# Channel mix with folded weights, and six fills a side in the second attention, in a four-stage kernel

## Chip, core and metric

The kernel runs on one core of a Trainium2 chip. Its time is the device time of one execution in microseconds, here the median of three runs. The profile is one further execution; its times count from the first instruction.

## What is computed

Four layers on x, eight batches of 512 tokens and 128 dimensions, each with a norm ahead of it and one behind it, added to x. The middle two are those that the change touches:

```python
# channel mix
x_prev = concatenate([zeros((B, 1, C)), x[:, :-1, :]], axis=1)
xr = mu_r * x + (1.0 - mu_r) * x_prev
xk = mu_k * x + (1.0 - mu_k) * x_prev
r = sigmoid(einsum('btc,dc->btd', xr, W_r))
k = einsum('btc,dc->btd', xk, W_k)
out = r * einsum('btc,dc->btd', square(relu(k)), W_v)

# second attention, 16 heads of 8, causal, with a linear bias
attn = einsum('bhqd,bhkd->bhqk', q, k) / sqrt(hd) + alibi
attn = where(causal, attn, finfo.min)
out = einsum('bhqk,bhkd->bqhd', softmax(attn), v).reshape(Bb, Tt, C) @ Wo + bo
```

The first layer is another attention, the last a mixture of eight experts with a shared one.

## The kernel before

Every engine runs its own straight program, and semaphores alone order the engines. The stages follow one another; within a stage each engine works through turns, one a batch, in a software pipeline. `B` is 8, `NT` 4 tiles of 128 tokens, `on(b)` says that batch b exists.

**Channel mix** (`ffn_turn` on each engine). A turn b normalises batch b, projects batch b - 1 and finishes batch b - 2. VectorE makes `xn`, ScalarE copies its transpose to `xt_pad`, VectorE mixes x with x shifted by one token twice (`shifted` L1103, `mixed` L1109). To multiply at f32's exactness by way of fp32r, each operand is split in a high part (ScalarE) and a low part (`mixed_lo` on GpSimd, `k_act_lo` on VectorE), and `split_mm` (L1286 to L1288) issues three products for each one. GpSimd squares relu (L637) and computes `rstd` and `prstd` (L593). The function `turns` runs the turns 2 to 6 in a loop on the chip (`Fori`).

**Second attention**. A turn has four groups of four heads. A group has eight units a side. The early side computes scores for their maximum, which VectorE reduces (`negmax`, L1167); the late side computes transposed scores with the maximum in them, two groups behind, which ScalarE exponentiates (`pt`, L843). TensorE issues masks (L1516) and scores (L1520) for each unit into a ring of three two-bank units (`unit_ps`, twice, and `score_ps`); a fill waits for the reader of the third fill before it. Other steps stand between the units at places that `plan2` gives: `project` makes the next `ka` or `qa` (L1286, split by VectorE's pass at L1132), `values` multiplies `pt` by v for a group (L1475), `turn_max` transposes the maxima, `turn_values` the outputs, `turn_ao`, `out`, `v`, `turn_x` and the norm steps belong to a batch and stand in the last two groups. VectorE's steps `turn_values`, `project` and `turn_x` run one unit late, behind the next reduction. Turns 1 to 6 are a loop on the chip:

```python
turn(0)
with eng.Fori(1, B - 1) as b:
    turn(b)
turn(B - 1)
turn(B)
```

The whole text of what the diff touches:

Of the kernel before, what the change touches and what calls it, by code (L numbers as in the profile page):

```python
# [20 lines left out]
P = 128  # L21
B = 8
# [27 lines left out]
def build(nc, a, out):  # L50

    with ExitStack() as ctx:
# [42 lines left out]
        turned_hi = sb("turned_hi", [P, 3, P], F32R)  # L95
        turned_lo = sb("turned_lo", [P, 3, P], F32R)
# [75 lines left out]
        with ExitStack() as stack:  # L172
            sb = scope(stack)
            xt_pad = sb("xt_pad", [P, T + 1])
            shifted = sb("shifted", [P, 2, T])
            mixed = sb("mixed", [P, 2, T])
            mixed_hi = sb("mixed_hi", [P, 2, T], F32R)
            mixed_lo = sb("mixed_lo", [P, 2, T], F32R)
            k_relu = sb("k_relu", [P, T])
            k_act = sb("k_act", [P, T])  # L180
            k_act_hi = sb("k_act_hi", [P, T], F32R)
            k_act_lo = sb("k_act_lo", [P, T], F32R)
            gate = sb("gate", [P, NT, P])
            gated = sb("gated", [P, NT, P])
# [15 lines left out]
        with ExitStack() as stack:  # L200
# [30 lines left out]
            "w_lo": [(4, 0), (0, 0), (6, 0), (2 * NE + 1, 0)],  # L231
            "dve_const": [(11, 0), (1, 0), (1, 0), (0, 0)],
# [9 lines left out]
            "proj_hi": [(0, 0), (0, 1), (0, NPROJ), (0, 0)],  # L242
# [15 lines left out]
            "shift_ok": [(0, 0), (0, 2), (0, 0), (0, 0)],  # L258
            "mix_ok": [(0, 0), (0, 2), (0, 0), (0, 0)],
            "mix_hi_ok": [(0, 0), (0, 2), (0, 0), (0, 0)],  # L260
            "mix_lo_ok": [(0, 0), (0, 2), (0, 0), (0, 0)],
            "k_act_ok": [(0, 0), (0, 1), (0, 0), (0, 0)],
            "k_act_hi_ok": [(0, 0), (0, 1), (0, 0), (0, 0)],
            "k_act_lo_ok": [(0, 0), (0, 1), (0, 0), (0, 0)],
# [111 lines left out]
        UNITS2 = 2 * NT  # L376

        def project_bank(b, n):

            return proj_ps[1 if isinstance(b, int) and b == 0 and n == 1 else 0]  # L380

        def early_ps(k):
            return score_units[2 * k % len(score_units)]

        def late_ps(i):
            return score_units[(2 * i + 1) % len(score_units)]

        def early_parts(u):
            return divmod(u, 2)

        def late_parts(u):
            back, pair = divmod(u, 2)
            return NT - 1 - back, 1 - pair
# [6 lines left out]
        def plan2(b):  # L400
# [23 lines left out]
            for i in range(2):  # L424
                put(last, 4 + i, "project", 1, i)
# [1315 lines left out]
```

## Time and profile before

| | us |
|---|---|
| median of three runs | 1772.81 (1771.29 to 1772.89) |
| profiled execution | 1779.97 |
| its span, first to last instruction | 1778.2 |
| first attention | 0 to about 602 |
| channel mix | 602 to 713.7 |
| second attention | 713.7 to 1377.9 |
| experts | 1377.9 to 1778.2 |

PE is TensorE, PEld its weight loads, DVE VectorE, ACT ScalarE, POOL GpSimd. A busy time is the time in which an engine executes. PEclk is the granted clock of TensorE as a share of 2.4 GHz; 0.50 is its lower level, 1.2 GHz. In a timeline the bracket at the end of a row gives the idle time of the engine before it and what released it; "issue" means that the profile shows nothing it waited for.

### The profile page before, as it was taken

Reading aid. Unit: us, or ns where it says so; the run is one execution under the profiler, and the core shown is the slowest. Engines: PE = TensorE matmul, PEld = TensorE weight load, DVE = VectorE, ACT = ScalarE, POOL = GpSimd, SP = SyncE. Lnnn points to the kernel's source line nnn. Section 1 sums busy time; section 2 is a strip of 40 time slices with the busy share of each in tenths; the row PEclk is TensorE's granted clock in tenths of the full one; section 3 lists DMA queues with packets and bytes.
Section 4 is the critical chain, followed back from the end, with each engine's and each line's share of the span. In section 5 each row is a group of like instructions: output and inputs, shape, how many; then the busy total and the mean of one; then the engine's idle time right before and its main releaser. Section 6 shows DMA issues by size and latency. Waiting matters only on the chain.

```text
span 1778.2 us, 33844 instructions
## 1 busy us (share of the span) xinstructions
PE 1559.5 (88%) x11170; PEld 942.4 (53%) x11170; DVE 1081.4 (61%) x2306; ACT 875.5 (49%) x2019; POOL 585.9 (33%) x753
## 2 busy tenths in 40 slices
PE   6899999999988555799898988989897899999997
PEld 3344444444444345455454555555553677777775
DVE  4676766766766688545454455445442666666775
ACT  4666666656665222244343443434443555555553
POOL 2665555655655344000000000000000255555555
PEclk9999999899899655566666676667666899999999
DMA  6100000000000000000000000000000100000000
GB/s 134 21 1 1 1 0 0 0 0 0 0 1 1 18 1 0 2 2 3 2 3 3 2 3 3 2 3 3 2 3 1 46 1 7 6 6 6 6 6 12
DMA packets 40260, 13.87 MB, mean 8 GB/s; under 512 B 23440, under 2 KB 39836, under 8 KB 40148
## 3 DMA queue, kind: packets, MB, share of 16 engines
q1 hardware_dynamic: 40148, 12.27, 3.0%
q8 instruction: 83, 1.36, 0.3%
q14 instruction: 29, 0.24, 0.0%
HBM read 9.64 MB, written 2.10 MB: 7 GB/s over the span
## 4 chain that ended last, share of the span: by engine, by line
PE 36%; issue 13%; POOL 8%; DVE 6%; ACT 3%; DMA 0%; POOLq 0%; SPq 0%; DVEq 0%; ACTq 0%
PE proj_ps L1475 7%; POOL act_lo L672 6%; PE unit_ps L1516 4%; PE proj_ps L1286 3%; PE unit_ps L1520 3%; PE proj_ps L1288 2%; PE proj_ps L1287 2%; PE score_ps L1520 2%; DVE negmax L1167 2%; PE score_ps L1516 2%; ACT pt L843 1%; PE proj_ps L1459 1%; PE proj_ps L1448 1%; PE unit_ps L1286 1%; PE unit_ps L1288 1%
## 5 line engine op out<-in xcount | busy, mean ns | idle before, releaser
L1167 DVE TENSOR_REDUCE negmax<-unit_ps 128x2 f32<-128x256 f32 (+3 forms) x168 | 137.2, 817 | 247.4 <-PE unit_ps L1520 246.8
L610 POOL TENSOR_TENSOR on_diag<-probs,ident 128x256 f32<-128x256 f32 x256 | 186.8, 730 | 213.3 <-ACT probs L734 211.4
L734 ACT ACTIVATE probs<-unit_ps,negmax 128x128 f32<-128x128 f32 (+3 forms) x352 | 183.7, 533 | 80.2 <-DVE negmax L1043 79.0
L672 POOL TENSOR_TENSOR act_lo<-act_s,act_hi 128x512 fp32r<-128x512 f32 x128 | 164.0, 1289 | 143.9 <-ACT act_hi L875 143.6
L593 POOL TENSOR_TENSOR rstd<-var,power 128x4 f32<-128x4 f32 x32 | 34.7, 1083 | 439.3 <-DVE var L925 439.2
L1043 DVE TENSOR_REDUCE negmax<-unit_ps 128x2 f32<-128x256 f32 (+3 forms) x176 | 142.1, 819 | 56.4 <-PE unit_ps L1380 52.0
L843 ACT ACTIVATE pt<-unit_ps 128x256 f32<-128x256 f32 (+3 forms) x176 | 123.7, 704 | 87.3 <-PE unit_ps L1520 85.4
L1516 PE MATMUL unit_ps<-sub_bf 32*128 32x128 bf16 (+3 forms) x2752 | 124.7, 225 | 40.3 <-issue 17.1
L1380 PE MATMUL unit_ps<-k_all,q_all 64*128 64x128 f32 (+3 forms) x704 | 150.8, 507 | 0.0
L1239 DVE TENSOR_TENSOR act_f<-silu,unit_ps 128x512 f32<-128x512 f32 x144 | 97.4, 685 | 74.1 <-ACT silu L891 69.3
L891 ACT ACTIVATE silu<-unit_ps 128x512 f32<-128x512 f32 x144 | 85.2, 597 | 110.6 <-PE unit_ps L1288 103.2
L1475 PE MATMUL proj_ps<-pt,va 128*32 128x512 f32 (+3 forms) x1024 | 133.5, 693 | 2.0 <-issue 2.0
L1516 PEld LDWEIGHTS unit_ps<-sub_bf 32*128 32x128 bf16 x2752 | 88.0, 108 | 88.3 <-issue 57.6
L593 POOL TENSOR_TENSOR prstd<-pvar,power 128x4 f32<-128x4 f32 x32 | 33.4, 1044 | 301.2 <-DVE pvar L925 300.5
L615 POOL TENSOR_TENSOR diag_parts<-on_diag 128x128 f32<-128x128 f32 x256 | 119.2, 465 | 22.9 <-POOL on_diag L610 5.6
L1286 PE MATMUL unit_ps<-xt_hi,e_hi 128*128 128x512 f32 x288 | 116.9, 406 | 1.4 <-DVE wr_lo L1203 1.4
L1288 PE MATMUL unit_ps<-xt_hi,e_lo 128*128 128x512 f32 x288 | 114.4, 397 | 0.0
L1287 PE MATMUL unit_ps<-xt_lo,e_hi 128*128 128x512 f32 x288 | 114.2, 397 | 0.0
L1286 PE MATMUL proj_ps<-xt_hi,w_hi 128*128 128x512 f32 x192 | 96.4, 502 | 15.8 <-DVE xt_lo L948 8.9
L1167 DVE TENSOR_REDUCE negmax<-score_ps 128x2 f32<-128x256 f32 (+3 forms) x88 | 73.4, 834 | 59.4 <-PE score_ps L1520 59.4
L734 ACT ACTIVATE probs<-score_ps,negmax 128x384 f32<-128x384 f32 (+3 forms) x160 | 84.0, 539 | 42.3 <-DVE negmax L1043 42.1
L1043 DVE TENSOR_REDUCE negmax<-score_ps 128x2 f32<-128x768 f32 (+1 forms) x80 | 65.6, 820 | 57.9 <-PE score_ps L1380 57.9
(241 smaller groups left out, 3630.5 us busy)
## 6 DMA issues: line engine op xcount, KB each, us to landing
x<-in_L_attn_x SPq DMA_DIRECT2D x8, 256.0 KB, 4.5
out<-x SPq DMA_DIRECT2D x8, 256.0 KB, 2.3
qa<-negmax_rows SPq DMA_DIRECT2D x64, 8.0 KB
w_raw<-in_L_attn_P_q SPq DMA_DIRECT2D x1, 512.0 KB, 4.9
w_raw<-in_L_attn_P_k SPq DMA_DIRECT2D x1, 512.0 KB, 6.9
w_raw<-in_L_attn_P_v SPq DMA_DIRECT2D x1, 512.0 KB, 7.9
po_raw<-in_L_attn_P_o SPq DMA_DIRECT2D x1, 512.0 KB, 4.4
e_raw<-in_L_ffn_Wg SPq DMA_DIRECT2D x4, 128.0 KB, 2.2
```

What stands on the lines that cost most here:

```text
L610: nc.gpsimd.tensor_tensor(on_diag[:, u % 2], probs[:, u % NU, :, P * t:P * (t + 1)], ident[:].unsqueeze(1).broadcast_to([P, 2, P]), ALU.mu ...
L672: nc.gpsimd.tensor_tensor(act_lo[:, n % NA, i], (act_s if n else act_f)[:, i], act_hi[:, n % NA, i].bitcast(F32), ALU.subtract).then_inc(s ...
L734: nc.scalar.activation(probs[:, u % NU, i, 0:w], score_units[u % NU][:, i, 0:w], ACT.Exp, bias=negmax[:, t, 2 * c + i:2 * c + i + 1], accu ...
L843: nc.scalar.activation(pt[:, late[1] % 2, 2 * pair:2 * pair + 2, j, P * j:T], late_ps(UNITS2 * g + u)[:, :, 0:T - P * j], ACT.Exp).then_in ...
L1043: v.tensor_reduce(negmax[:, t, 2 * c:2 * c + 2], score_units[u % NU][:, :, 0:P * (t + 1)], AX_X, ALU.max, negate=True).then_inc(s["unit_ma ...
L1167: v.tensor_reduce(negmax[:, t, GH * g + 2 * pair:GH * g + 2 * pair + 2], early_ps(k)[:, :, 0:P * (t + 1)], AX_X, ALU.max, negate=True).the ...
L1286: mm(dst, lhs[0], rhs[0], start=start, stop=False, skip_group_check=True)
L1287: mm(dst, lhs[0], rhs[1], start=False, stop=False, skip_group_check=True)
L1288: return mm(dst, lhs[1], rhs[0], start=False, stop=stop, skip_group_check=True)
L1380: ins = mm(score_units[u % NU][:, i, 0:w], q_all[rows, c % 2, P * t:w], k_all[rows, c % 2, 0:w], start=False, stop=True, skip_group_check= ...
L1475: ins = mm(proj_ps[1][SLOT * i:SLOT * (i + 1), P * j:T], va[:, j, GH * n + i], pt[:, n % 2, i, j, P * j:T], start=j == 0, stop=j == NT - 1 ...
L1516: mm(unit[:, i, at + cols.start:at + cols.stop], sub_bf[rows, 0, part], sub_bf[rows, mask, part, cols], start=r == 0, stop=False, skip_gro ...
```

## The change

The program grows straight: `ffn_turns` and `attention_turns` write every turn out, and SyncE's loop for the rows of maxima too. Start-up no longer makes a low part of the channel mix's weights.

*Channel mix.* VectorE multiplies the transposed W_r and W_k by mu and by 1 - mu once (`now_and_last`). TensorE multiplies the plain transposed x and the same tensor one column earlier by these, in f32, and k_act by W_v in f32. The mixing, the casts and the low parts go. `xt_pad`, `k_relu`, `k_act`, `gate` and `gated` have two buffers, and the banks of PSUM alternate by batch.

```diff
-                    split_mm(proj_ps[0][:], (turned_hi[:, W_K], turned_lo[:, W_K]), (mixed_hi[:, 1], mixed_lo[:, 1]),
-                             True, True).then_inc(s["proj"], 1)
+                    mm(k_bank(b - 1)[:], now_and_last[:, K, NOW], xt_now[:, 1:T + 1], start=True, stop=False, skip_group_check=True)
+                    mm(k_bank(b - 1)[:], now_and_last[:, K, LAST], xt_now[:, 0:T], start=False, stop=True,
+                       skip_group_check=True).then_inc(s["proj"], 1)
...
-                        ins = split_mm(proj_ps[1][:, cols], (mixed_hi[:, 0, cols], mixed_lo[:, 0, cols]),
-                                       (turned_hi[:, W_R], turned_lo[:, W_R]), t == 0, t == NT - 1)
+                        for part in (NOW, LAST):
+                            first = P * t + 1 - part
+                            ins = mm(r_bank(b - 1)[:, P * t:P * (t + 1)], xt_now[:, first:first + P], now_and_last[:, R, part],
+                                     start=t == 0 and part == NOW, stop=t == NT - 1 and part == LAST, skip_group_check=True)
...
             def ffn_turn(b):
+                if on(b - 2):
+                    rstds(1, b - 2, "pn", pvar, prstd)
+                if on(b - 1):
+                    pool.wait_ge(s["relu_ok"], level("relu_ok", 1, b - 1, 1))
+                    if on(b - 3):
+                        pool.wait_ge(s["kv"], level("kv", 1, b - 3, 1))
+                    relu = k_relu[:, (b - 1) % 2]
+                    nc.gpsimd.tensor_tensor(k_act[:, (b - 1) % 2], relu, relu, ALU.mult).then_inc(s["k_act_ok"], 1)
                 if on(b + 1):
                     rstds(1, b + 1, "ln", var, rstd)
```

*Second attention.* A fill holds one or two tiles; a group has six fills a side:

```diff
+        EARLY_TILES = ((0, 1), (2,), (3,))
+        LATE_TILES = ((3, 2), (1,), (0,))
+        SLOTS = 2 * len(EARLY_TILES)
...
+            put(last, 0, "turn_x", 1)
             put(last, 1, "turn_max", 0, last - 1)
-            put(last, 2, "out", -1)
-            put(last, 2, "turn_x", 1)
+            put(last, 1, "turn_ao", -1)
+            put(last, 2, "project", 1, 0)
+            put_values(last, 2, 0, 0)
+            put(last, 3, "out", -1)
+            put(last, 4, "project", 1, 1)
             put(last, 4, "post_stats", -1)
-            for i in range(2):
-                put(last, 4 + i, "project", 1, i)
-            put(last, 5, "values", 0, 0)
-            put(last, 6, "post_add", -1)
-            put(last, 6, "turn_values", 0, 0)
+            put(last, 5, "turn_values", 0, 0)
+            put(last, 5, "post_add", -1)
```

In the other groups `project` stands at slots 0 and 4, `values` at 1, `turn_max` at 3, `turn_values` at 5. `v` and `out` go to the bank of the projections. Reductions and exponentials remain one for each tile and pair.

Three places in the order of the instructions. TensorE in a steady turn of the channel mix, before; y_ps takes the product with W_v, the two proj_ps are K and R:

```order
730 L1286 MATMUL y_ps<-turned_hi,k_act_hi 128x128
731 L1287 MATMUL y_ps<-turned_lo,k_act_hi 128x128
732 L1288 MATMUL y_ps<-turned_hi,k_act_lo 128x128
733 L1286 MATMUL proj_ps<-mixed_hi,turned_hi 128x512
734 L1287 MATMUL proj_ps<-mixed_lo,turned_hi 128x512
735 L1288 MATMUL proj_ps<-mixed_hi,turned_lo 128x512
736 L1293 MATMUL turn_ps<-ident,xn 128x128 x4
737 L1286 MATMUL proj_ps<-turned_hi,mixed_hi 128x128
738 L1287 MATMUL proj_ps<-turned_lo,mixed_hi 128x128
739 L1288 MATMUL proj_ps<-turned_hi,mixed_lo 128x128
```

The same engine now, a whole turn; the unit_ps of L1440 is R:

```order
672 L1417 MATMUL turn_ps<-f_turned,k_act 128x128 x4
673 L1425 MATMUL unit_ps<-ident,xn 128x128 x4
674 L1432 MATMUL proj_ps<-xt_pad,now_and_last 128x512
675 L1433 MATMUL proj_ps<-xt_pad,now_and_last 128x512
676 L1440 MATMUL unit_ps<-now_and_last,xt_pad 128x128 x8
```

A turn has 12 + 3 + 4 + 12 products and transposes before, 4 + 4 + 2 + 8 now, and the transposes stand ahead of K.

VectorE in the same stage, before:

```order
382 L1101 REGISTER_ALU
383 L1103 TENSOR_SCALAR shifted<-xt_pad,one_minus_mu 128x512 x2
384 L1106 ISA
385 L1108 ISA
386 L1109 SCALAR_TENSOR_TENSOR mixed<-xt_pad,mu,shifted 128x512
387 L1108 REGISTER_ALU
388 L1109 SCALAR_TENSOR_TENSOR mixed<-xt_pad,mu,shifted 128x512
389 L1113 TENSOR_TENSOR k_act_lo<-k_act,k_act_hi 128x512
390 L955 REGISTER_ALU
391 L957 TENSOR_SCALAR delta<-gated,pmv,prstd 128x128 x4
392 L960 ISA
393 L960 TENSOR_TENSOR x<-x,delta 128x512
```

And now, a whole turn:

```order
375 L948 TENSOR_SCALAR xn<-x,mv,rstd 128x128 x4
376 L1107 TENSOR_TENSOR gated<-gate,turn_ps 128x512
377 L928 BN_STATS pst<-gated 128x6 x4
378 L930 MEMSET waited 1x1
379 L932 BN_AGGR pmv<-pst 128x2 x4
380 L934 TENSOR_SCALAR pvar<-pmv 128x4
381 L928 BN_STATS st<-x 128x6 x4
382 L930 MEMSET waited 1x1
383 L932 BN_AGGR mv<-st 128x2 x4
384 L934 TENSOR_SCALAR var<-mv 128x4
385 L966 TENSOR_SCALAR delta<-gated,pmv,prstd 128x128 x4
386 L969 TENSOR_TENSOR x<-x,delta 128x512
```

The next batch's statistics (st, mv, var) moved ahead of delta and the sum, and five instructions of the mixing are gone.

VectorE at the end of a group of the second attention, before (turn 8 of 9):

```order
651 L1141 RECIPROCAL inv_total<-proj_ps 128x16
652 L1143 TENSOR_TENSOR ao<-proj_ps,inv_total 128x4x32
653 L1167 TENSOR_REDUCE negmax<-unit_ps 128x2
654 L1132 SCALAR_TENSOR_TENSOR qa<-qk_part,neg_is_lo,proj_ps 128x512
655 L1167 TENSOR_REDUCE negmax<-unit_ps 128x2
656 L1177 CAST negmax_parts<-negmax 128x4x4
657 L1179 TENSOR_TENSOR negmax_parts<-negmax,negmax_parts 128x4x4
658 L1167 TENSOR_REDUCE negmax<-score_ps 128x2
```

And now:

```order
502 L1130 SCALAR_TENSOR_TENSOR ka<-qk_part,neg_is_lo,proj_ps 128x512
503 L1166 TENSOR_REDUCE negmax<-unit_ps 128x2 x2
504 L1166 TENSOR_REDUCE negmax<-score_ps 128x2
505 L1166 TENSOR_REDUCE negmax<-unit_ps 128x2
506 L1130 SCALAR_TENSOR_TENSOR qa<-qk_part,neg_is_lo,proj_ps 128x512
507 L1176 CAST negmax_parts<-negmax 128x4x4
508 L1178 TENSOR_TENSOR negmax_parts<-negmax,negmax_parts 128x4x4
509 L1166 TENSOR_REDUCE negmax<-unit_ps 128x2 x2
```

Before, one reduction (row 655) stands between the pass for qa and the end of the group, where negmax_parts is made; now the pass is behind the last one. The outputs' reciprocal and product (651, 652), which stood ahead of the pass, come behind the first reductions of the next group.

## Rows read from the trace of the kernel before

**Rows 1.** Stages: us; PE, PEld, DVE, ACT, POOL busy (count); PEclk; DMA share; GB/s.

```profile
602.00:713.70 111.70, 61.97 (x248) 52.44 (x249) 96.38 (x291) 30.67 (x53) 49.62 (x42) 0.52 0.03 7
713.70:1377.90 664.20, 588.56 (x6892) 349.51 (x6893) 317.53 (x674) 270.04 (x416) 15.10 (x15) 0.67 0.01 2
```

**Rows 2.** The same columns for one steady turn of the channel mix.

```profile
653.43:666.45 13.02, 7.91 (x31) 6.68 (x32) 11.45 (x36) 3.32 (x7) 5.73 (x6) 0.50 0.00 0
```

**Rows 3.** Timeline of that turn: start, duration, engine, line, operation, [idle before <-releaser].

```profile
653.15 2.52 POOL L643 TENSOR_TENSOR mixed_lo<-mixed,mixed_hi 128x512 fp32r<-128x512 f32 x2 [1.31 <-ACT mixed_hi L783]
653.22 3.05 DVE L957 TENSOR_SCALAR delta<-gated,pmv,prstd 128x128 f32<-128x128 f32 x4
...
659.74 1.71 DVE L939 TENSOR_SCALAR xn<-x,mv,rstd 128x128 f32 x4 [1.23 <-POOL rstd L593]
...
663.51 0.88 DVE L1103 TENSOR_SCALAR shifted<-xt_pad,one_minus_mu 128x512 f32<-128x512 f32 x2
...
664.31 1.41 DVE L1109 SCALAR_TENSOR_TENSOR mixed<-xt_pad,mu,shifted 128x512 f32<-128x512 f32 x2
...
665.63 0.69 DVE L1113 TENSOR_TENSOR k_act_lo<-k_act,k_act_hi 128x512 fp32r<-128x512 f32 x1
```

**Rows 4.** Timeline at the ends of the channel mix.

```profile
607.78 0.80 PE L1286 MATMUL proj_ps<-mixed_hi,turned_hi 128*128 128x512 f32 x1 [9.66 <-POOL mixed_lo L643]
...
621.31 1.12 DVE L939 TENSOR_SCALAR xn<-x,mv,rstd 128x128 f32 x4 [0.51 <-POOL rstd L593]
...
685.65 1.82 DVE L939 TENSOR_SCALAR xn<-x,mv,rstd 128x128 f32<-128x128 f32 x4 [1.12 <-POOL rstd L593]
...
713.71 0.77 PE L1286 MATMUL proj_ps<-xt_hi,wqk_hi 128*128 128x512 f32 x1 [5.43 <-DVE xt_lo L948]
```

**Rows 5.** Timeline of TensorE: plain f32 products and transposes in other stages.

```profile
562.58 7.13 PE L1328 MATMUL proj_ps<-vw,po_turned 128*128 128x512 f32 x16
...
924.67 2.08 PE L1494 MATMUL proj_ps<-wvo_raw,aot 128*128 128x128 f32 x8
926.54 1.06 PE L1293 MATMUL proj_ps<-ident,xn 128*128 128x128 f32 x4
```

**Rows 6.** Busy time in stretches of the second attention, columns as in rows 1.

```profile
892.15:898.98 6.83, 6.07 (x112) 3.87 (x102) 4.91 (x8) 4.78 (x7) 0.00 (x0) 1.00 0.01 2
898.98:909.22 10.24, 9.84 (x100) 5.13 (x100) 4.97 (x18) 2.97 (x5) 1.01 (x1) 0.50 0.01 2
...
1199.35:1209.59 10.24, 8.80 (x172) 5.64 (x166) 6.83 (x12) 6.26 (x9) 0.00 (x0) 1.00 0.01 3
```

**Rows 7.** Timeline of TensorE: values blocks at two boundaries.

```profile
904.73 4.50 PE L1475 MATMUL proj_ps<-pt,va 128*32 128x512 f32 x32
...
936.60 3.99 PE L1475 MATMUL proj_ps<-pt,va 128*32 128x512 f32 x32
...
951.45 4.50 PE L1475 MATMUL proj_ps<-pt,va 128*32 128x512 f32 x32
...
1261.20 3.83 PE L1475 MATMUL proj_ps<-pt,va 128*32 128x512 f32 x32
...
1275.64 3.44 PE L1475 MATMUL proj_ps<-pt,va 128*32 128x512 f32 x32
```

**Rows 8.** Waits of TensorE in the second attention: total us, times, longest.

```profile
PE unit_ps L1516 <- issue: 17.1, 5, 3.7
PE unit_ps L1516 <- DVE negmax L1167: 15.0, 23, 0.9
...
PE proj_ps L1286 <- DVE ka L1132: 7.6, 7, 1.1
```

**Rows 9.** Timeline of VectorE behind the last values block of a turn.

```profile
1265.64 1.22 DVE L1167 TENSOR_REDUCE negmax<-unit_ps 128x2 f32<-128x1024 f32 x1 [6.79 <-PE unit_ps L1520]
...
1266.78 0.74 DVE L1132 SCALAR_TENSOR_TENSOR qa<-qk_part,neg_is_lo,proj_ps 128x512 fp32r<-128x512 f32 x1
...
1267.43 1.11 DVE L957 TENSOR_SCALAR delta<-y_sum,pmv,prstd 128x128 f32<-128x128 f32 x4
```

More of the change, by code:

```diff
@@ L173, in build @@
             sb = scope(stack)
[L174 to L184, printed above, removed]
+            xt_pad = sb("xt_pad", [P, 2, T + 1])
+            k_relu = sb("k_relu", [P, 2, T])
+            k_act = sb("k_act", [P, 2, T])
+            gate = sb("gate", [P, 2, NT, P])
+            gated = sb("gated", [P, 2, NT, P])
         with ExitStack() as stack:
@@ new lines, in ffn_turns, with fill_ps, early_fill @@
+        def ffn_turns(turn):
+            for b in range(B + 2):
+                turn(b)
+        EARLY_TILES = ((0, 1), (2,), (3,))
+        LATE_TILES = ((3, 2), (1,), (0,))
+        SLOTS = 2 * len(EARLY_TILES)
+        GROUP_UNITS = 2 * NT
+        PIECES = ((0, 1, 2, 3),)
+        def project_bank(b, n):
+            return proj_ps[1 if b == 0 and n == 1 else 0]
+        def fill_ps(n):
+            return score_units[n % len(score_units)]
+        def early_fill(s):
+            return EARLY_TILES[s // 2], s % 2
@@ L400, in plan2, with late_fill, units_until, early_columns @@
+        def late_fill(s):
+            return LATE_TILES[s // 2], 1 - s % 2
+        def units_until(tiles, s):
+            return sum(len(tiles[i // 2]) for i in range(s + 1))
+        def early_columns(t):
+            return P * t if t == 1 else 0
+        def late_columns(j):
+            return P if j == 2 else 0
         def plan2(b):
[L402 removed]
+            steps = [[] for _ in range(GROUPS * SLOTS)]
             def put(g, u, step, off, n=0):
[L405 to L406 removed]
@@ new lines, in put_values @@
+            def put_values(g, at, off, n):
+                for k in range(len(PIECES)):
+                    put(g, at + k, "values", off, len(PIECES) * n + k)
+            last = GROUPS - 1
+            for g in range(last):
+                put(g, 0, "project", 0, 2 * (g + 1))
+                put_values(g, 1, -1, g + 1)
+                put(g, 3, "turn_max", -1 if g == 0 else 0, (g - 1) % GROUPS)
+                put(g, 4, "project", 0, 2 * (g + 1) + 1)
+                put(g, 5, "turn_values", -1, g + 1)
@@ L445, in turns2, with attention_turns @@
             turn(B)
+        def attention_turns(turn):
+            for b in range(B + 1):
+                turn(b)
         LAG = 2
@@ L562, in _ @@
                 expert_in(e)
-            with sp.Fori(0, B) as b:
+            for b in range(B):
                 for g in range(GROUPS):
@@ L1527, in wait_late_read @@
[L1527 to L1544 removed]
+            AFTER, BEFORE = 1, 2
```

376 lines of the change are left out of this document (167 added, 209 removed).

## The prediction, made before the changed kernel ran

> **What bounds the kernel now.** I read the busy time of each engine by stage first. Between the two attentions the channel mix takes 111.7 us; VectorE is busy for 96.38 of them, TensorE for 61.97, at a mean granted clock of 0.52. The second attention takes 664.2 us, 588.56 of them with TensorE busy, at 0.67 [rows 1]. Those two stages are what the diff touches; first attention and experts I take as they are.
>
> In the channel mix I looked at one steady turn. It lasts 13.02 us and VectorE works for 11.45 of them, TensorE for 7.91, GpSimd for 5.73, with the clock at its lower level, 1.2 GHz, all the way [rows 2]. The rest of VectorE's turn is mostly one wait, 1.23 us for the rstd that GpSimd makes [rows 3]. So VectorE bounds this stage, with a helper: four delta instructions take 3.05 us while GpSimd computes mixed_lo beside them, and 1.11 at a place without it [rows 3, 9]. The longer form is contention, not arithmetic.
>
> In the second attention I read the values blocks in time and the clock between them. A middle group lasts 17.07 us: 6.83 at 2.4 GHz, then 10.24 at 1.2 GHz [rows 6]. TensorE is busy in 6.07 of the first part and 9.84 of the second: it bounds the group, and no single wait does. A boundary (the last group of a turn and the first of the next) lasts from 904.73 to 951.45, 46.72 us [rows 7], and holds the loop's branch: TensorE waits 17.1 us in five such places for nothing but its own instructions [rows 8].
>
> **The channel mix.** The weights are multiplied by mu and 1 - mu once, so that shifted, mixed, their high and low parts and k_act's parts go. From VectorE's turn that takes 0.88 + 1.41 + 0.69 = 2.98 us, and with mixed_lo gone from GpSimd the deltas come back to 1.11, another 1.94 [rows 3, 9]. VectorE's turn is 11.45 - 2.98 - 1.94 = 6.5 us of work, about 7.0 with a wait.
>
> TensorE pays: split products become plain f32. An f32 product of 512 columns is two records, and 16 records run from 562.58 to 569.6 at 2.4 GHz: 0.87 us each, 1.74 at 1.2 GHz. Four of 128 columns take 1.87 us at 1.2 GHz (924.67 to 926.54), four transposes 1.06 [rows 5]. K is then 2 x 1.74 = 3.5, R eight at 0.47 = 3.7, kv four = 1.9, transposes 1.1: 10.2 us a turn at the lower level, 5.1 at the upper, against 7.91 now. A third bound is the chain K, relu, square, rstd, xn, transposes, next K, since rstd stands behind the square in GpSimd's queue: 3.5 for K, 1.71 for xn and 1.06 for the transposes [rows 3, 5] and, as an estimate, about 1 each for relu, square and rstd, some 8 to 9 at the lower level and 6 to 7 at the upper.
>
> So a turn is at least 7.0 us and at most 10.2. I choose 7.7, nearer the lower end: with work in nearly every microsecond at the lower level TensorE will be raised some of the time, but at the upper level it is left waiting for VectorE and can fall again. The second attention shows both.
>
> Now the path. Five turns run from the xn at 621.31 to that at 685.65, 12.87 each; at 7.7 they give back 5 x 5.17 = 25.9. Ahead of them, TensorE waits 9.66 us for the first mixed_lo [rows 4]; of that chain go shifted 0.88, mixed 1.41, one half of the split 1.26, and the cast between, which I estimate at the remaining 1.1: 4.7. The four multiplications of the weights (some 0.3 each, as one of xn's four tiles [rows 4]) fall into the end of the first attention; uncovered they cost 1.4. Behind them the first projection starts 28.06 us after the last xn [rows 4]. I put there two turns of 7.7 and 6.2 for the next stage's rstd, xn, transposes and two copies: 21.6, a gain of 6.4. Sum: 4.7 + 25.9 + 6.4 = 37.0. With turns of 10.2 it is 4.7 + 13.4 + 1.5 = 20, with 7.0 it is 4.7 + 29.4 + 7.9 = 42.
>
> **The second attention.** The same masks, scores, projections and values are issued; tiles 0 and 1 share a fill, so that a group has six fills a side instead of eight. TensorE's work stays. What moves is what it waits for. In VectorE's order the qa pass stood ahead of the last reduction of a group; now it is behind it and straight ahead of the first fill of the next, which needs it: 1.22 for the reduction and 0.74 for the pass [rows 9], about 1.2 of which TensorE sees. Against it stand the waits for negmax of now, 15.0 us in 23 places at the fills of unit_ps alone [rows 8], of which the wider slots take a part. I carry the middle groups (two in each of eight turns) at nothing, bounded by -0.5 and +1.0 each (-8 to +16).
>
> At the boundary the branch goes. Its price is not 3.4 us: the program has one boundary without a branch, behind the sixth turn of the loop, and there the first values block follows the last after 14.44 us (1261.20 to 1275.64) where it takes 14.85 with the branch (936.60 to 951.45) [rows 7]. VectorE is late next: it still has delta, the sum and two reductions in its queue. By that row the straight code alone gives 0.4 in each of five places, 2 us.
>
> The Trainium skill (Runtime: NRT & Kernel Launch, Instruction fetch mechanics) says that a taken branch breaks the sequential prefetch and stalls the engine until the target is fetched, a reason to unroll. The trace agrees on the stall, 17.1 us in five [rows 8]; by that rule alone the change would save all 17, by the row without a branch 2.
>
> The rest comes from the order. The second projection of the next turn waited for ka ahead of the last values block, 7.6 us in seven places [rows 8]; now the two projections lie two slots apart, which takes that wait away. New ones stand in its place: turn_max of the last group behind xt_lo, which VectorE does after that slot's reductions (about 1.3), and the first fill behind qa, itself behind the statistics. Laid out instruction by instruction with the durations above I get 43.7 us for a boundary, 3.0 less than now; the direct row gives 0.4. I take 2.2, nearer the layout because it has the real order: 7 boundaries x 2.2 = 15, bounded by 0 and 4.5 (0 to 31).
>
> **Sum.** 37 + 15 = 52 us. The profiled execution's span is 1778.2 (1779.97 with what lies around it), the median of the runs 1772.81, 0.4% under it. The span should be about 1726, the median 1721.
>
> **The rivals.**
> - *TensorE stays at the lower level and bounds the channel mix.* The stage's present clock of 0.52 speaks for it, the absence of long waits against it. Gain 20 instead of 37: 1738. Chance 0.18.
> - *The groups of the second attention hold the upper level longer.* One stretch of 10.24 us at full clock with 8.80 busy exists already [rows 6], against 6.83 with 6.07: 2.7 us of work at full, which takes up to 5.4 at half, for 3.4 of time. I count half of the 2.0 gained, 1.0 to 1.2 for each of 24 groups: 27 more, 1694. For it: fewer joints between fills. Against: the 1.2 us wait for qa. Chance 0.15.
> - *The group's end becomes the bound, slower than before.* Place: the qa pass behind the last reduction. If reduction (1.22), pass (0.74), the first reduction of the next group (1.22) and their hand-overs come one after another while TensorE has no free bank, a group grows by 3.4 us: 24 groups (the middle and the first ones) lose 82, and 82 - 52 = 30 slower is 1803. It decides above 2.2 us a group, where it eats the 52. Against it: VectorE works 317.53 of 664.2 us [rows 1] and can catch up. Chance 0.08.
> - *The branch's time and the order change nothing*: VectorE is the limit at the boundary as the row at 1261 shows, so only the channel mix gains: 1736. Chance 0.12.
> - *The clock never falls.* Chance 0.02. As a mechanism: the only long gaps of TensorE in the second attention are the five at the branch; without them it stays at 2.4 GHz, and of some 440 us now at the lower level (a mean of 0.67 is two thirds of 664.2) about 180 go, by 10.24 us a middle group [rows 6] shrinking to some 5.5: 1540.
>
> The Trainium skill (TensorE: Matmul & The Clock Gate, HAM oscillation) asks for no long idle gap between bursts if the clock is to stay up. The trace goes against it as the whole answer: the clock falls in every middle group, where the waits are about 1 us.
>
> **How the numbers follow.** The forecast has 0.45, and by itself spans 1708 to 1735. Below it lies 0.17, above it 0.38 with the two rivals near 1737 and the slower one. The range from 1690 to 1754 takes in the longer clock and the two small gains and leaves out the clock that never falls and the slower case. 0.2% (3.5 us) is about what a measurement of this kernel can tell from no change. Slower by more than that needs a loss of over 55 us in the second attention, or 25 there with the channel mix at its worst: 0.09. Within it 0.03. Faster 0.88.
>
> **What would show it.** Right: xn to xn in the channel mix 7 to 8.5 us with deltas of 1.1 and no row for mixed; first projection near 677; a boundary of 43 to 45 without a wait for issue; middle groups of 17 to 17.6. Wrong: turns of 10 us with TensorE full (first rival), groups under 16.5 (second), groups over 18 with TensorE waiting for qa (third). What would break the forecast most is a clock that behaves otherwise in the middle groups, since 1 us in each is 24 us.

## The result, and the profile after

| | before | after |
|---|---|---|
| median of four runs, us | 1772.85 (1771.29 to 1777.02) | 1668.47 (1665.09 to 1674.77) |
| profiled span, us | 1778.2 | 1673.0 |

The ratio is 0.941 [0.938, 0.944]: 104 us faster, where 52 were forecast. The direction was right; the time lies below the range, which ended at 1690. Two of the four runs of *six_looped* and two of the five of *qa_early_filled*, its profiled one among them, took 1.5 to 2.2% longer than the others at a lower clock; the ratios leave these out, and a time "by the ratio" is worked out from the ratio.

The stages and some stretches after, in the columns of [rows 1, 2, 6]: the channel mix, the second attention, one steady turn of the channel mix, two middle groups, a stretch of each level.

```profile
598.40:670.20 71.80, 48.53 (x261) 34.26 (x261) 60.81 (x255) 18.50 (x30) 26.23 (x26) 0.88 0.04 12
670.20:1272.80 602.60, 516.80 (x6892) 324.20 (x6892) 311.85 (x674) 260.60 (x416) 15.10 (x15) 0.73 0.01 3
626.61:633.61 7.00, 5.67 (x32) 4.07 (x32) 6.78 (x31) 1.78 (x3) 3.05 (x3) 1.00 0.00 0
838.04:852.91 14.87, 13.01 (x211) 8.48 (x209) 8.62 (x16) 7.49 (x12) 0.00 (x0) 0.83 0.01 4
1197.39:1210.11 12.72, 10.87 (x210) 6.87 (x209) 8.34 (x15) 7.49 (x12) 0.00 (x0) 1.00 0.01 4
848.00:858.20 10.20, 10.20 (x128) 5.76 (x124) 4.48 (x17) 2.91 (x6) 1.01 (x1) 0.50 0.01 2
1185.90:1220.00 34.10, 28.51 (x533) 17.74 (x525) 21.86 (x35) 20.14 (x31) 0.00 (x0) 1.00 0.01 3
```

The second attention issues the same 6892 TensorE instructions as before and takes 61.6 us less. TensorE's busy time falls by 71.8 us, its other time *rises* from 75.6 to 85.8. What changed is the clock: a mean of 0.73 means 2 x 0.27 x 602.6 = 325 us at the lower level, and before, at 0.67, it was 438. (The means are rounded to 0.01, so each of the two is good to some 6 us.) At the lower level the same block of products takes about twice as long, 4.49 us for 2.36 in the timeline of TensorE below, so these 113 us are worth up to 56. The last row shows the odd thing to be explained: 34 us at 2.4 GHz without a break, as there are from 970.8 on too, where the same groups at other places fall after 3 to 24 us.

Timeline of the channel mix after (see [rows 3, 4]): first K, the first and last of the six xn that make five turns, GpSimd's square, one set of deltas, the next stage's first product.

```profile
605.74 1.91 PE L1432 MATMUL proj_ps<-xt_pad,now_and_last 128*128 128x512 f32 x2
...
612.76 0.92 DVE L948 TENSOR_SCALAR xn<-x,mv,rstd 128x128 f32<-128x128 f32 x4
...
630.89 1.04 POOL L659 TENSOR_TENSOR k_act<-k_relu 128x512 f32<-128x512 f32 x1
...
631.87 1.10 DVE L966 TENSOR_SCALAR delta<-gated,pmv,prstd 128x128 f32<-128x128 f32 x4
...
647.64 1.11 DVE L948 TENSOR_SCALAR xn<-x,mv,rstd 128x128 f32<-128x128 f32 x4
...
670.19 0.76 PE L1285 MATMUL proj_ps<-xt_hi,wqk_hi 128*128 128x512 f32 x1 [5.43 <-DVE xt_lo L957]
```

The first projection comes 43.5 us earlier (713.71 to 670.19). Of these 3.6 are the first attention's, whose end scatters that much from run to run. The rest, 39.9: ahead of the turns 4.9, five turns of 6.98 (34.88 / 5) instead of 12.87, 29.5, behind them 28.06 - 22.55 = 5.5.

Timeline of TensorE after, values blocks and waits in a group that falls back and one that does not (see [rows 7]):

```profile
838.04 2.36 PE L1482 MATMUL proj_ps<-pt,va 128*32 128x512 f32 x32
...
842.06 0.32 PE L1521 MATMUL unit_ps<-sub_bf 32*128 32x128 bf16 x8 [0.64 <-DVE negmax L1166]
...
847.53 0.32 PE L1521 MATMUL unit_ps<-sub_bf 32*128 32x128 bf16 x8 [1.06 <-DVE qa L1130]
...
852.91 4.49 PE L1482 MATMUL proj_ps<-pt,va 128*32 128x512 f32 x32
...
880.61 3.06 PE L1482 MATMUL proj_ps<-pt,va 128*32 128x512 f32 x32
...
898.24 4.47 PE L1482 MATMUL proj_ps<-pt,va 128*32 128x512 f32 x32
...
1197.39 2.36 PE L1482 MATMUL proj_ps<-pt,va 128*32 128x512 f32 x32
...
1206.88 0.32 PE L1521 MATMUL unit_ps<-sub_bf 32*128 32x128 bf16 x8 [1.05 <-DVE qa L1130]
...
1210.11 2.14 PE L1482 MATMUL proj_ps<-pt,va 128*32 128x512 f32 x24
```

The groups at 838 and 1197 have the same instructions and the same wait for qa, 1.06 and 1.05 us. Behind the first the clock falls (the row from 848.00), behind the second it does not. These two take 14.87 and 12.72 us; the 16 middle groups sum to 225.8 us where they were 257.4: 2.0 each. From 852.91 by way of the turn's last block at 880.61 to 898.24 is a boundary, 45.33; the seven sum to 287.2 where they were 314.6: 3.9 each.

Waits of TensorE in the second attention after (see [rows 8]):

```profile
PE unit_ps L1521 <- DVE qa L1130: 25.7, 24, 2.0
PE unit_ps L1521 <- DVE negmax L1166: 16.6, 24, 1.3
PE proj_ps L1498 <- DVE ka L1130: 9.8, 6, 1.6
PE proj_ps L1469 <- DVE qa L1130: 8.0, 8, 1.3
PE proj_ps L1465 <- DVE xt_lo L957: 7.2, 7, 1.0
```

The waits for issue are gone and those for qa, at 24 fills, stand in their place.

### The profile page after: what moved, and what is told of

Same layout as the page of the kernel before. It is cut to its first block, busy times and chain, and to the rows that moved or that the text cites. A ratio compares the mean times of both kernels' runs of the same rounds, so it can differ in the third digit from the quotient of the medians.

```text
span 1673.0 us, 32507 instructions
## 1 busy us (share of the span) xinstructions
PE 1469.4 (88%) x11178; PEld 896.8 (54%) x11178; DVE 1039.2 (62%) x2269; ACT 853.4 (51%) x1995; POOL 562.6 (34%) x737
## 4 chain that ended last, share of the span: by engine, by line
PE 50%; issue 18%; DVE 15%; POOL 9%; ACT 5%; SPq 1%; DMA 1%; POOLq 0%; ACTq 0%; DVEq 0%
POOL act_lo L687 6%; PE proj_ps L1482 6%; PE proj_ps L1285 6%; PE unit_ps L1379 5%; PE unit_ps L1525 4%; PE proj_ps L1286 4%; PE proj_ps L1287 4%; PE proj_ps L1327 4%; PE unit_ps L1521 4%; DVE negmax L1166 3%; DVE negmax L1051 2%; ACT probs L749 2%; DVE delta L966 1%; DVE qa L1130 1%; PE score_ps L1521 1%
## 5 line engine op out<-in xcount | busy, mean ns | idle before, releaser
L1166 DVE TENSOR_REDUCE negmax<-unit_ps 128x2 f32<-128x768 f32 (+3 forms) x160 | 130.8, 846 | 175.1 <-PE unit_ps L1525 174.7
L1051 DVE TENSOR_REDUCE negmax<-unit_ps 128x2 f32<-128x256 f32 (+3 forms) x176 | 141.9, 818 | 56.3 <-PE unit_ps L1379 50.6
L851 ACT ACTIVATE pt<-unit_ps 128x256 f32<-128x256 f32 (+1 forms) x192 | 114.2, 631 | 110.6 <-PE unit_ps L1525 110.4
L1521 PE MATMUL unit_ps<-sub_bf 32*128 32x32 bf16 (+3 forms) x2816 | 121.7, 223 | 44.4 <-DVE qa L1130 25.7
L1166 DVE TENSOR_REDUCE negmax<-score_ps 128x2 f32<-128x256 f32 (+2 forms) x96 | 71.8, 776 | 81.0 <-PE score_ps L1525 81.0
L1482 PE MATMUL proj_ps<-pt,va 128*32 128x512 f32 (+3 forms) x1024 | 109.0, 582 | 2.6 <-DVE ao L1141 2.6
```

The source lines that it names most:

```text
L1051: v.tensor_reduce(negmax[:, t, 2 * c:2 * c + 2], score_units[u % NU][:, :, 0:P * (t + 1)], AX_X, ALU.max, negate=True).then_inc(s["unit_ma ...
L1166: v.tensor_reduce(negmax[:, t, GH * g + 2 * pair:GH * g + 2 * pair + 2], fill_ps(2 * (SLOTS * g + u))[:, :, at:at + P * (t + 1)], AX_X, AL ...
L1482: ins = mm(proj_ps[1][SLOT * i:SLOT * (i + 1), P * j:T], va[:, j, GH * g + i], pt[:, g % 2, i, j, P * j:T], start=j == 0, stop=j == NT - 1 ...
L1521: mm(unit[:, i, mask_at + cols.start:mask_at + cols.stop], sub_bf[rows, 0, part], sub_bf[rows, mask, part, cols], start=start and r == 0, ...
```

## The experiments

Times are medians of four runs or more beside runs of the kernel before on the same chip; gains are against those.

### The parts alone

*mix_alone* is the kernel before with the channel mix of the change, *attn_alone* with its second attention. *straight_alone* only writes the second attention's loops out. *six_looped* is the kernel after with those loops back on the chip.

```diff
# straight_alone, against before
-            turn(0)
-            with eng.Fori(1, B - 1) as b:
+            for b in range(B + 1):
                 turn(b)
-            turn(B - 1)
-            turn(B)
...
-            with sp.Fori(0, B) as b:
+            for b in range(B):
```

```diff
# six_looped, against after
-        def attention_turns(turn):
-            for b in range(B + 1):
-                turn(b)
+        def attention_turns(turn, eng):
+            turns2(eng, turn)
...
-            for b in range(B):
+            with sp.Fori(0, B) as b:
```

> The kernel before with the new channel mix alone; the second attention keeps its eight units and its loop. Theory (two separate gains that add up): the channel mix gives the 40 to 44 us by which the first projection of the second attention moved, so 1729 to 1733, and the second attention stays at 664 us with groups of 17 us. Rival (the second attention gains because it starts at another moment of the clock): its groups fall below 16 us here too, and the time is under 1715.

> The kernel before with the new second attention alone, old channel mix. Theory (two separate gains that add up): the second attention falls from 664 to about 602 us, so 1708 to 1714. Rival (it gains because of the moment at which it starts): groups stay at 17 us and the time is over 1750.

> The kernel before with only the second attention's turns and the loop for the rows of maxima written out; eight units, old order, old channel mix. Theory A (the order of steps and the six fills keep TensorE's clock up): only the branch goes, 0.4 to 0.6 us in five places, so 1769 to 1771 and groups of 17 us. Theory B (straight code keeps the clock up): most of the 62 us appear here, so under 1735, groups under 16 us.

> The changed kernel with turns 1 to 6 of the second attention back in a loop on the chip, and the loop for the rows of maxima too; six fills and the new order stay. Theory A (order and six fills): the time stays near the changed kernel's, 1670 to 1690, with a wait for issue of about 3 us at each of five boundaries. Theory B (straight code): groups back at 17 us, over 1715.

| | us | before | ratio |
|---|---|---|---|
| mix_alone | 1736.4 | 1774.14 | 0.979 [0.976, 0.982] |
| attn_alone | 1708.82 | 1774.14 | 0.963 [0.961, 0.966] |
| straight_alone | 1757.36 | 1774.14 | 0.991 [0.988, 0.994] |
| six_looped | 1680 by the ratio | 1774.14 | 0.947 [0.943, 0.951] |

The parts add: 37.7 + 65.3 = 103.0 of 104.4, with mix_alone 3 us above what was expected of it. The second attention in mix_alone, attn_alone and straight_alone, by stage:

```profile
665.40:1332.50 667.10, 591.73 (x6893) 351.57 (x6894) 317.31 (x674) 270.28 (x416) 15.10 (x15) 0.66 0.01 2
```

```profile
705.23:1308.00 602.77, 516.91 (x6892) 324.31 (x6893) 311.99 (x674) 260.83 (x416) 15.11 (x15) 0.73 0.01 3
```

```profile
705.20:1355.60 650.40, 571.57 (x6893) 341.88 (x6894) 315.91 (x674) 269.74 (x416) 15.12 (x15) 0.70 0.01 2
```

The second attention takes the same 603 us behind the old channel mix as behind the new one. Straight code alone is worth 16.8 us (11 to 21 by its interval), where its expectation had 3 to 5 or over 39. Between the first values block and the last, the trace is 13.8 us shorter, and little of that lies at the branch: the five intervals that held it go from 14.9 to 15.0 us to 14.0 to 14.5, 3.5 together, and the ones ahead of them from 31.9 to 31.0 or 32.0. The middle groups give 7.8: in the first five turns they were 17.1 to 17.6, now most are 16.3 to 16.5, and the stage's clock goes from 0.67 to 0.70. The kernel before has both lengths already: 16.1 to 16.4 in its sixth and seventh turns. TensorE's waits in straight_alone (in the kernel before: negmax at score_ps 13.2, pt 4.0):

```profile
PE unit_ps L1513 <- DVE negmax L1164: 20.6, 27, 0.9
PE score_ps L1513 <- DVE negmax L1164: 19.5, 21, 1.1
PE unit_ps L1513 <- ACT pt L840: 10.1, 9, 1.2
```

The 17.1 us for issue are gone, and there are 11.9 more for negmax and 6.1 more for pt; TensorE's time not busy is 78.8 us where it was 75.6. So no waiting was saved in sum. With the loop kept, six fills still give 94 of the 104 us.

The Trainium skill (Runtime: NRT & Kernel Launch, Instruction fetch mechanics) gives the broken prefetch as a reason to unroll; the 17 us that the rule alone would have saved are what straight_alone measured. The trace shows most of them away from the branch, in middle groups at a higher mean clock, so the equal size does not show that the stall was their cause.

### One tile a fill, in the new order

*eight_fills* is the kernel after with one tile in each fill; every step stays behind the tile that it stood behind, but for those behind a group's first fill (the first projection and `turn_x`), which come one fill earlier.

```diff
-        EARLY_TILES = ((0, 1), (2,), (3,))
-        LATE_TILES = ((3, 2), (1,), (0,))
+        EARLY_TILES = ((0,), (1,), (2,), (3,))
+        LATE_TILES = ((3,), (2,), (1,), (0,))
...
             def put(g, u, step, off, n=0):
+                u += 2 if u > 0 else 1
```

> The changed kernel with one tile in each fill, eight fills a side; every step stays behind the same tile as in the changed kernel, code straight. Theory M (merging two tiles in a fill keeps the clock up): the 48 us between straight code alone and the whole second attention come back, 1710 to 1720, groups of 16.4 us. Theory O (the order of the steps does it): 1660 to 1685, groups of 15 us or less.

1716.67 beside 1771.28, ratio 0.970 [0.966, 0.974], a gain of 54.6. Its second attention:

```profile
666.50:1319.20 652.70, 562.10 (x6893) 336.93 (x6894) 312.26 (x674) 266.88 (x416) 15.12 (x15) 0.71 0.01 2
```

That is the channel mix (37.7) and straight code (16.8), 54.5: with eight fills the new order gives nothing that stands clear of the intervals, some 5 to 8 us, and two tiles in a fill give the other 49 (the kernel after, run again, gained 103.6). The 16 middle groups sum to 256.4 us here and to 225.8 with six fills, the seven boundaries to 306.4 and 287.2. By the mean clocks, 0.71 and 0.73, there are 379 and 325 us at the lower level, which I estimate at 27 of the 49; the rest is time that TensorE needs or waits at either level.

### Is it the waits?

*values_later* puts values one fill later. *qa_early* issues turn_max and the second projection one slot earlier, so that qa is ready in more of the groups.

```diff
# values_later
-                put_values(g, 1, -1, g + 1)
+                put_values(g, 2, -1, g + 1)
```

```diff
# qa_early
-                put(g, 3, "turn_max", -1 if g == 0 else 0, (g - 1) % GROUPS)
-                put(g, 4, "project", 0, 2 * (g + 1) + 1)
+                put(g, 2, "turn_max", -1 if g == 0 else 0, (g - 1) % GROUPS)
+                put(g, 3, "project", 0, 2 * (g + 1) + 1)
```

> The changed kernel with the values block of the first three groups behind the third fill instead of the second. Theory M: within 10 us of the changed kernel, 1660 to 1680. Theory O with the values block as the step that counts: over 1700, groups of 16 us and more.

> The changed kernel with the transposed maxima behind the third fill and the second projection behind the fourth instead of the fifth, so that VectorE's pass for qa comes ahead of the group's last reduction. The wait for qa, 25.7 us in 24 places, is what changes. If a wait is worth its own length: 1640 to 1648. If the clock falls because of this wait: groups near 12.7 us and 1600 to 1635. Rival (the wait for the next reduction takes its place): 1660 to 1675.

values_later 1703.62, ratio 0.964 [0.960, 0.968]; qa_early 1706.66, 0.963 [0.960, 0.966]: they lose 35 and 38 us of the gain. So six fills need their order as well, and qa_early missed all three times that were expected of it. qa_early by stage and in one middle group, and its waits:

```profile
670.50:1309.30 638.80, 574.98 (x6893) 356.91 (x6893) 314.52 (x674) 263.42 (x416) 15.10 (x15) 0.67 0.01 2
839.64:856.46 16.82, 15.91 (x211) 9.40 (x209) 8.44 (x15) 7.62 (x12) 0.00 (x0) 0.70 0.01 3
```

```profile
PE score_ps L1521 <- DVE negmax L1166: 19.2, 23, 0.9
PE unit_ps L1521 <- DVE qa L1130: 11.2, 10, 1.9
```

The wait for qa falls from 25.7 to 11.2 us, TensorE's other time in the stage from 85.8 to 63.8, and the stage grows by 36 us: the clock is back at 0.67. Shorter waits are not what made the kernel fast.

### Filling the wait

The rival to "less waiting" was that the clock decides, by what TensorE does around the wait. *filled_wait* gives it work there: three f32r products of 512 columns over all 128 rows into the bank of the group's first early fill, which nothing reads and the masks overwrite, ahead of the wait for qa. The work that the reference needs is unchanged.

```diff
-                            pe.wait_ge(s["proj_lo"], level("proj_lo", 2, b, 2 * g + 2))
                             wait_fill_free(b, 2 * k)
+                            if u == 0:
+                                for _ in range(3):
+                                    mm(fill_ps(2 * k)[:, 0], wqk_hi[:, 0].rearrange("p h r -> p (h r)"),
+                                       wqk_hi[:, 0:NT].rearrange("p w h r -> p (w h r)"), start=True, stop=True, skip_group_check=True)
+                            pe.wait_ge(s["proj_lo"], level("proj_lo", 2, b, 2 * g + 2))
```

*filler_two* and *filler_six* have two and six products, *filler_elsewhere* three at the third fill (`u == 2`), *thin_filler* three over 32 rows (`wqk_hi[0:SLOT, ...]`), *filler_first_turn* three at u == 0 and at every fill of the first turn. *qa_early_filled* and *qa_early_both* are qa_early with three at u == 0, and at 0 and 4. *before_filled* has the three in the kernel before. All of these products are work added.

> The changed kernel with three products of 512 columns that nobody reads ahead of the first fill of each group, in the bank that this fill overwrites, where TensorE waits for qa: work in place of the wait, the wait's end unchanged. Theory (TensorE's clock falls because it has too little to do at the group's end): the upper level holds, groups of about 12.7 us, 1620 to 1645. Rival (the fill of this wait does not move the clock): at the lower level the three products take longer than the wait, 1670 to 1690.

> The changed kernel with the three products that nobody reads ahead of the third fill of each group, where TensorE doesn't wait, instead of ahead of the first. Theory W (the clock falls for the thin stretch at the group's end): work added here only costs, 24 groups and more by 0.65 to 1.3 us, 1680 to 1700. Theory D (any more work in the group holds the clock): at or under the changed kernel's time, 1635 to 1665, groups near 13 us.

> The changed kernel with six such products ahead of the first fill of each group, twice as many as fit in the wait for qa. Theory W: the upper level holds at least as long as with three, but 0.6 us more a group is paid, 1640 to 1665. Rival (three sufficed by chance of timing): groups of several lengths as with none, 1670 to 1700.

> The changed kernel with two unread products over the whole array ahead of the first fill of each group instead of three. Theory F with a sharp lower end: groups of several lengths, 1650 to 1675. If two hold the clock as well as three: 1632 to 1645.

> Three products ahead of the first fill of each group as before, and in the first turn, which runs at the lower level throughout, ahead of every early fill. Theory (with more to do TensorE's clock rises in that turn too): its 60 us up to the first values block shrink to 40 to 50, 1625 to 1640. Rival (it stays at the lower level): 20 products more at the lower level cost up to 25 us, 1650 to 1670.

> As the three unread products ahead of the first fill of each group, which gave 1644, but over 32 rows of the array instead of 128, the same columns. Theory F (products over the whole array hold the clock): they do not help, 1668 to 1695, groups of 15 us and more. Theory B (that TensorE is busy in the wait is what counts): 1640 to 1655, groups near 13 us.

> The order with the second projection one slot earlier, which took the wait for qa away and ran at 1707 with groups of 16.6 us, with the three unread products ahead of the first fill of each group. Theory F (the earlier place took the last large products from the group's end): groups of 12.5 to 13 us, 1630 to 1650. Rival (the order itself is slow): 24 times 0.65 more, 1715 to 1730.

> The order without the wait for qa, three unread products ahead of the first and of the fifth early fill of each group. Theory F (more large products hold the clock longer): the boundaries gain too, groups of 13.2 to 13.8, 1630 to 1655. Rival (the second place is where large products already stand, so it only costs): 1660 to 1690.

> The kernel before (loop, eight units, old channel mix) with three products of 512 columns over the whole array that nobody reads ahead of the first early fill of each group. Theory (the stretch of small fills at the group's end is what lets the clock fall): the groups of 17.4 us shrink to 13 to 15 although work is added, 1690 to 1730. Rival (the kernel before is held by waits, not by the clock): 32 times 0.65 to 1.3 us more, 1790 to 1810.

> The changed kernel once more, unaltered, beside the next two on one chip: 1660 to 1680.

| | us | ratio to before | mean clock of the stage |
|---|---|---|---|
| after_again | 1666.01 | 0.942 [0.938, 0.946] | 0.73 |
| filled_wait | 1644.31 | 0.930 [0.925, 0.936] | 0.80 |
| filler_two | 1654.84 | 0.934 [0.931, 0.937] | 0.78 |
| filler_six | 1655.84 | 0.937 [0.934, 0.939] | 0.81 |
| thin_filler | 1674.68 | 0.944 [0.941, 0.948] | 0.72 |
| filler_elsewhere | 1705.69 | 0.964 [0.962, 0.967] | 0.73 |
| filler_first_turn | 1674.89 | 0.947 [0.945, 0.949] | 0.79 |
| qa_early_filled | 1644 by the ratio | 0.927 [0.923, 0.932] | not used |
| qa_early_both | 1707.58 | 0.966 [0.959, 0.973] | 0.77 |
| before_filled | 1775.78 | 1.003 [1.001, 1.005] | 0.70 |

Four of these expectations were missed: filler_elsewhere and filler_first_turn came out 5 to 6 us above the case that they bear out, qa_early_both and before_filled fit neither of theirs.

filled_wait by stage, and one middle group with the filler's place in it:

```profile
664.30:1242.40 578.10, 507.35 (x6988) 318.67 (x6989) 311.69 (x674) 260.17 (x416) 15.10 (x15) 0.80 0.01 3
729.60:780.80 51.20, 45.11 (x817) 29.40 (x809) 35.04 (x70) 29.22 (x47) 1.01 (x1) 1.00 0.01 3
890.26:902.98 12.72, 11.55 (x213) 7.32 (x211) 8.35 (x15) 7.49 (x12) 0.00 (x0) 1.00 0.01 4
```

```profile
898.45 0.94 PE L1566 MATMUL unit_ps<-wqk_hi 128*128 128x512 f32 x3
899.76 0.32 PE L1521 MATMUL unit_ps<-sub_bf 32*128 32x128 bf16 x8 [0.36 <-DVE qa L1130]
```

96 products more, 24 us less. The group at full clock lasts 12.72 us with them as without (1197.39 to 1210.11): they lie in the wait and cost nothing there, and a stretch of 51 us at the upper level appears. At 0.80 the lower level has 231 us left of 578.1. That groups of 12.7 would hold was wrong, though: the middle groups of the first seven turns are 12.7 to 17.1, and of the gain 6 us lie in the 16 middle groups (219.4 for 225.8) and 18 in the boundaries (269.5 for 287.2). The same three products at another place make the kernel 37 us slower, with groups of 16.6. Over 32 rows they take 0.62 to 0.79 each at the lower level, and fill the wait too (for qa 3.6 us in 12 places are left):

```profile
894.73 0.79 PE L1566 MATMUL unit_ps<-wqk_hi 32*128 32x512 f32 x1
895.32 0.62 PE L1566 MATMUL unit_ps<-wqk_hi 32*128 32x512 f32 x1
895.75 0.62 PE L1566 MATMUL unit_ps<-wqk_hi 32*128 32x512 f32 x1
```

These lie in a group of 19.6 us; the kernel is no faster than the one after. So it isn't the filled time alone: at the same columns and the same place, the products over 128 rows gain 24 us and those over 32 rows none.

With the filler the order that was slower by 38 us (qa_early, 1707) becomes one of the two fastest (1644), some 60 us gained by adding work alone, in an order where only ten fills waited for qa. More products are not better: six cost 11 us against three, with intervals that touch, two and three are not told apart, and in qa_early_both the groups are 13.9 us in some turns and 16 to 20 in others. In the first turn more filler only cost: behind the channel mix's 54.6 us at the upper level there are 71.7 at the lower one, in filled_wait as in the kernel after, and with the filler at every fill too, where the first values block then comes at 748.4 instead of 726.3. And in the kernel before the three products raise the clock too, with groups of 16.1 and 18.2, but only by what they cost. There my theory missed. It is no test of a filled wait either: in the old order TensorE waits for qa at three fills only, 5.3 us, so the products are mostly time added.

```profile
707.30:1375.00 667.70, 602.60 (x6989) 356.36 (x6989) 318.05 (x674) 269.70 (x416) 15.12 (x15) 0.70 0.01 2
```

### GpSimd beside the channel mix

*pool_beside* gives GpSimd two products of 512 elements in each turn of the channel mix, of whose result nothing is used.

```diff
+                if on(b - 2):
+                    pool.wait_ge(s["dve_const"], setup_level("dve_const", 1, 5))
+                    folded = now_and_last[:].rearrange("p i j d -> p (i j d)")
+                    for i in range(2):
...
+                        nc.gpsimd.tensor_tensor(beside[:, i], folded, folded, ALU.mult).then_inc(beside_ok, 1)
```

> The changed kernel with two 512-column products on GpSimd in each turn of the channel mix, beside VectorE's deltas, as mixed_lo stood there before; nobody reads them. Theory (the deltas' 3.05 us were contention with GpSimd): four deltas take about 3 us again and a turn 8.5 to 9 instead of 7.0, 1680 to 1688. Rival (the deltas were long for another reason): turns of 7.0, 1664 to 1672.

1677.86 beside 1768.28, ratio 0.950 [0.946, 0.955], 2 us under what was expected; the turns are 8.4 to 9.5 us instead of 7.0, the first projection starts at 685.4. VectorE, then GpSimd:

```profile
636.25 1.10 DVE L976 TENSOR_SCALAR delta<-gated,pmv,prstd 128x128 f32<-128x128 f32 x4
637.38 0.69 DVE L979 TENSOR_TENSOR x<-x,delta 128x512 f32<-128x512 f32 x1
637.99 2.58 DVE L958 TENSOR_SCALAR xn<-x,mv,rstd 128x128 f32<-128x128 f32 x4
...
645.14 1.41 DVE L979 TENSOR_TENSOR x<-x,delta 128x512 f32<-128x512 f32 x1
...
662.71 3.31 DVE L976 TENSOR_SCALAR delta<-gated,pmv,prstd 128x128 f32<-128x128 f32 x4 [1.12 <-POOL prstd L614]
```

```profile
637.42 2.56 POOL L670 TENSOR_TENSOR beside<-now_and_last 128x512 f32<-128x512 f32 x2
...
663.64 2.04 POOL L670 TENSOR_TENSOR beside<-now_and_last 128x512 f32<-128x512 f32 x2
```

In the steady turns the products fall beside xn here, not beside the deltas. xn takes 2.58 us instead of 1.11, the sum beside k_act's square 1.41 instead of 0.69, the deltas stay at 1.10. In the turn behind the last of these xn the products do fall beside the deltas, and these take 3.31 us, where they took 1.82 in the same turn of the kernel after. So each instruction is long only where one of GpSimd's products of 512 elements works beside it, which is what [rows 3, 9] were read to say. The Trainium skill (SBUF — State Buffer, Who interferes with whom) says that the two engines share a pair of ports and that, where VectorE works in a mode that uses both its pairs, the second comer is blocked until the first is done. The trace agrees in that xn is delayed each time; GpSimd's pair takes 2.56 us beside the xn at 637.99 and 2.04, twice its 1.04 for the square, beside another.

The second attention of pool_beside, behind a channel mix of another length, takes 594.5 us instead of 602.6, at a mean clock of 0.74: what stands ahead of it can move its clock by 8 us, so that its 1677.86 is not the channel mix alone.

## Why the prediction was right or wrong, point by point

- **VectorE bounds the channel mix**: right. In the turn after it works 6.78 of 7.00 us. Its work was put at 6.5, its turn with a wait at 7.0, and that is what was measured; I had chosen 7.7, for a TensorE that falls to the lower level between. It stayed at the upper one for 54.6 us, with 5.67 of 7.00 us busy. The terms, forecast and measured: 4.7 and 4.9 ahead, 25.9 and 29.5 in five turns, 6.4 and 5.5 behind; 37.0 and 39.9 by this profile, 37.7 by mix_alone.
- **The deltas' long form is contention**: right, by the turn after (1.10) and by pool_beside (3.31).
- **Boundaries, 15 us, bounded by 0 and 31**: the sum measured 27.4, inside the bounds and nearer the layout (3.0 each) than the row without a branch. The waits named were nearly right: qa 1.07 us each in 24 places for 1.2, xt_lo 1.03 in seven for 1.3, none for issue. The projection's wait for ka did go away, but others came that I had not named: `out` now waits for ka, 9.8 us in six, and `v` for qa, 8.0 in eight. That the wider slots take a part of negmax's wait was right: 16.6 at unit_ps for 15.0, but 1.3 at score_ps for 13.2.
- **Straight code, 2 us**: wrong, 16.8. I read the place of the branch, where 3.5 were to be had, and did not ask why the middle groups of the sixth and seventh turns were already 1 us shorter than those ahead of them.
- **"I carry the middle groups (two in each of eight turns) at nothing"**: this is the step that failed. They gave 31.6 us, 2.0 each, outside the bounds of 0.5 and 1.0 whichever way their signs are read. Of the 52 us that the forecast lacks, these are 31.6 and the boundaries 12.4. The bounds were made of waits and VectorE's durations, with the pattern of 6.83 us at the upper level and 10.24 at the lower taken as fixed. It was not, and the stage's gain was made there: TensorE's time not busy grew from 75.6 to 85.8 us and the stage still shrank by 61.6, with some 113 us less at the lower level.
- **The rival that named it** (groups hold the upper level longer, chance 0.15) had the right mechanism and too small a price: 1.0 to 1.2 us for each of 24 groups, 1694. Its cause, fewer joints between fills, is borne out by eight_fills: without the merged fills 49 us are lost, though by my estimate only 27 of them by the clock. Its argument against, the wait for qa, did not prevent the gain, but it cost something: the products put into it in filled_wait gave 22 to 24 us more.
- **The slower rival** (the group's end becomes the bound): its wait came, about 1 us a group, and did not decide.
- **The two rivals near 1737**: neither came. TensorE did not bound the channel mix (turns of 7.00 us at 2.4 GHz), and the boundaries did change, by 27.4 us.
- **The clock never falls**: no. 325 us are left at the lower level. Its sum was off as well: 440 us shrinking as 10.24 does to 5.5 lose 204, not 180. The Trainium skill (TensorE: Matmul & The Clock Gate, HAM oscillation) asks for no long idle gap between bursts. The traces agree with the prediction's objection: straight_alone takes the five long gaps away and the clock still falls in every middle group. Another section of that page (A second HAM failure mode: psum-queue depth-cycling) tells of a kernel whose small idles between groups of products make the clock swing. filled_wait agrees with that, 0.73 to 0.80; qa_early does not, as its waits are shorter and its clock is 0.67, nor does thin_filler, whose filled wait leaves it at 0.72.

What stays open is the rule by which the clock rises and falls. The runs show that the same three products gain 24 us at one place and lose 37 at another, that over 32 rows they gain nothing, and that two groups of equal instructions and waits can go either way. Why a group goes one way is not shown. Nor do the runs say how many places would have to be changed to hold the upper level from 670 on.

## What to carry to other kernels

Where a profile shows TensorE swinging between its two levels, the time at each is a result of the order and not a constant: price a change to such a stage with the shortest and the longest groups that its traces show as the two ends of the range (here 12.7 us, at the upper level throughout, and 17.4 before or 18.6 after, where the clock falls). What follows a wait can cost as much as the wait: filling 24 waits of about 1 us gave 22 to 24 us though nothing uses the products, and taking waits away lost 38. Unread products over all 128 rows are worth a trial there, and only a trial, since at another fill they lost 37. The fastest kernels here are the one after with three such products, and the same with turn_max and the second projection a slot earlier: 0.930 and 0.927 of before, not told apart.

## What the hardware showed unexpectedly

Adding 96 products made the kernel 22 to 24 us faster, and the same columns over a quarter of the rows did not. Taking away 14.5 us of waits for qa made it 38 us slower. And after 54.6 us at the upper level in the channel mix, TensorE has 71.7 us at the lower one from the end of the channel mix on, in the kernel after and in most of the others, 41.0 with six products at a wait. In attn_alone, where the old channel mix ran at the lower level, the clock rises just as late, 65 us behind the first projection.
